# Cross-attention maxima moved into the two banks of the first feed-forward product, without unread matmuls

### What does this kernel compute?

```python
h1 = _ln(x, n1_g, n1_b)
x = _attn(h1, h1, q1, k1, v1, o1_w, o1_b, heads) + x        # 256 tokens, D=320, 20 heads
h2 = _ln(x, n2_g, n2_b)
x = _attn(h2, context, q2, k2, v2, o2_w, o2_b, heads) + x   # context: 77 x 192
h3 = _ln(x, n3_g, n3_b)
proj = h3 @ ff_w1 + ff_b1
a, g = jnp.split(proj, 2, axis=-1)                          # 1280 each
ff = a * jax.nn.gelu(g, approximate=False) @ ff_w2 + ff_b2
return ff + x
```

### Which lines change?

For the cross-attention maxima that steps 3 to 7 need, groups u = 0 to 3 are done at the end of the step before, and groups 4 to 7 in blocks T = 1, 2 and 3 instead of T = 2 to 6. All eight use the banks `ps_ff1`. Group 0 stands between ff1 of the last tile and ff2 of tile 7, group 1 before ff2 of tile 8, group 2 after it, group 3 after the first self-attention scores. The turn of the maxima moves from T=7 to T=4 and the turn of the context from T=1 to T=4. The first `values1` of a step now waits for all eight reductions. The two pairs of `unread` runs, four matmuls each, two at a step's end and two in its blocks T = 2 and 3, are left out there.

```diff
--- before.py
+++ after.py
@@ -213,12 +213,24 @@
 
         MAX2_AT_1 = {3: (0, 1), 4: (2, 3), 5: (4, 5), 6: (6, 7)}
 
+        EARLY2, EARLY2_REST, EARLY2_BANKS = 4, {1: (4,), 2: (5,), 3: (6, 7)}, (0, 0, 1, 0, 1, 0, 1, 0)
+
+        def early2(i):
+
+            return 2 < i < B
+
         def max2_at(i):
-            return MAX2_AT_1 if i == 1 else MAX2_AT
+            return EARLY2_REST if early2(i) else MAX2_AT_1 if i == 1 else MAX2_AT
+
+        def mt2_at(i):
+            return 4 if early2(i) else MT2_AT
+
+        def max2_banks(i, u):
+            return [ps_ff1[EARLY2_BANKS[u]]] * 2 if early2(i) else ps_f2
 
         def ctx_at(i):
 
-            return 1 if i > 2 else 3
+            return 4 if early2(i) else 1 if i > 2 else 3
 
         MAX_AT = {"v": (0,), "oproj": (1,), 3: (2,), 4: (3,), "q2": (4,), 5: (5, 6), 6: (7, 8), 7: (9,)}
 
@@ -904,7 +916,7 @@
 
                 on, tab = streams_of(i), ring(streams_of(i), before_of(i))
                 for T in range(NT):
-                    if T == MT2_AT and CROSS in on:
+                    if T == mt2_at(i) and CROSS in on:
                         max_row(1, i - 1, ps_f2[1])
                     if SELF in on and T:
                         exps1(T, i, tab["st", T][0])
@@ -1208,8 +1220,11 @@
 
 
                 (T0, nt), h = MAX2_PAIRS[u // 2], u % 2
+                early = early2(e + 1)
                 if u == 0:
-                    if not tail(on):
+                    if early:
+                        pe.wait_ge(ffp_done.sem, ffp_done.at(e - 2, NM - 1))
+                    elif not tail(on):
                         pe.wait_ge(out_ready.sem, out_ready.at(e - 2))
                         if SELF in on:
                             pe.wait_ge(qk_lo.sem, qk_lo.at(e + 1))
@@ -1218,7 +1233,11 @@
                         pe.wait_ge(v_copied.sem, v_copied.at(1))
                     pe.wait_ge(q2_spread.sem, q2_spread.at(e))
                     pe.wait_ge(k2_spread.sem, k2_spread.at(e))
-                if u >= 2:
+                if early and u == 1:
+                    pe.wait_ge(max2_red.sem, max2_red.at(e, 1))
+                if early and u == 2:
+                    pe.wait_ge(ffp_done.sem, ffp_done.at(e - 2))
+                if u >= 2 + early:
                     pe.wait_ge(max2_red.sem, max2_red.at(e, u - 1))
                 for T in range(T0, T0 + nt):
                     for q in range(KT):
@@ -1267,6 +1286,8 @@
                     pe.wait_ge(freed.sem, freed.at(i + step_offset, count))
 
                 pe.wait_ge(ffp_done.sem, ffp_done.at(i - 3))
+                if early2(i):
+                    pe.wait_ge(max2_red.sem, max2_red.at(i - 1))
                 if QKV in on:
                     pe.wait_ge(tr_lo[0].sem, tr_lo[0].at(i + 1))
                 return ps_pv[b]
@@ -1396,11 +1417,12 @@
                     if SELF in on and T:
                         scores1(T, i, take(tab, ("st", T), i))
                     if CROSS in on:
-                        if T in FILL_MAX2 and FFN in before_of(i) and SELF in on:
+                        if T in FILL_MAX2 and FFN in before_of(i) and SELF in on and not early2(i):
                             unread(FILL_MAX2[T], take_pv(0, 0, i, on, bank_of))
                         for u in max2_at(i).get(T, ()):
-                            maxima2(u, i - 1, on, ps_f2)
-                    if T == MT2_AT and CROSS in on:
+                            maxima2(u, i - 1, on, max2_banks(i, u))
+                    if T == mt2_at(i) and CROSS in on:
+                        pe.wait_ge(out_ready.sem, out_ready.at(i - 3))
                         max_turn(1, i - 1, ps_f2[1])
                     if T in qk_at(on)[0] and QKV in on:
                         qk(qk_at(on)[0][T], i + 1, on)
@@ -1549,6 +1571,8 @@
                 def tile(m):
                     if FFN in on:
                         ff1(m, i - 2, bank_of)
+                    if early2(i + 1) and m == NM - 1:
+                        maxima2(0, i, on, max2_banks(i + 1, 0))
                     if FFN in on and m > 1:
                         ff2(m - 2, i - 2, on)
 
@@ -1595,15 +1619,21 @@
                         transposes(0, i + 2, flat[take(tab, ("tr", 0), i)])
                     if m == TR2_AT and QKV not in on and CROSS in on:
                         transposes(2, i - 1, flat[take(tab, ("late", 2), i)])
+                if early2(i + 1):
+                    maxima2(1, i, on, max2_banks(i + 1, 1))
                 if FFN in on:
                     ff2(NM - 2, i - 2, on)
+                if early2(i + 1):
+                    maxima2(2, i, on, max2_banks(i + 1, 2))
                 if QKV in on:
-                    if FFN in on:
+                    if FFN in on and not early2(i + 1):
                         pe.wait_ge(ffp_done.sem, ffp_done.at(i - 2, NM - 1))
                         unread(FILL_MAX, ps_ff1[(NM - 2) % 2])
                     scores1(0, i + 1, take(tab, ("st", 0), i))
+                if early2(i + 1):
+                    maxima2(3, i, on, max2_banks(i + 1, 3))
                 if FFN in on:
-                    if QKV in on:
+                    if QKV in on and not early2(i + 1):
                         unread(FILL_FF, ps_ff1[(NM - 2) % 2])
                     ff2(NM - 1, i - 2, on)
 
@@ -2039,7 +2069,7 @@
                         phase_c(T)
                     if CROSS in on:
                         for u in max2_at(i).get(T, ()):
-                            reduce2(u, i - 1, ps_f2)
+                            reduce2(u, i - 1, max2_banks(i, u))
                     if QKV in on and CROSS in on and T == 1 and i <= 2:
                         tr_lo_part(0, i + 1, ps_t0)
                     if T in qk_at(on)[0] and QKV in on:
@@ -2228,6 +2258,8 @@
                 for m in range(5, NM):
                     if m == TR1_AT + 1 and NORM1 in on:
                         tr_lo_part(0, i + 2, flat[tab["tr", 0][0]])
+                    if m == NM - 1 and early2(i + 1):
+                        reduce2(0, i, max2_banks(i + 1, 0))
                     tile(m)
                     pairs_maxima(m)
                     if m == 5 and NORM1 in on:
@@ -2236,6 +2268,9 @@
                         normalise(2, i - 1, i, "late")
                     if m == TR2_AT and QKV not in on and CROSS in on:
                         tr_lo_part(2, i - 1, flat[tab["late", 2][0]])
+                if early2(i + 1):
+                    for u in range(1, EARLY2):
+                        reduce2(u, i, max2_banks(i + 1, u))
                 if FFN in on:
                     output(i - 2)
 
```

### What does the profiler show before the change?

The page is one execution under the profiler, slowest core; times in us unless marked ns, Lnnn a source line. Parts: engine busy times, 40 slices in busy tenths (PEclk is TensorE's granted clock), DMA queues, the critical chain, the costliest instruction groups (busy, mean ns, idle before and its releaser), DMA issues.

```text
span 694.8 us, 17476 instructions; the slowest of 8 cores (690.7 to 694.8 us)
## 1 busy us (share of the span) xinstructions
PE 597.1 (86%) x5964; PEld 423.1 (61%) x5964; DVE 450.5 (65%) x969; ACT 316.3 (46%) x473; POOL 182.7 (26%) x188
## 2 busy tenths in 40 slices
PE   4867766794789999999999999999999989987987
PEld 4624433352446775687567766776578657864876
DVE  4877967557778676777677757785777566332421
ACT  0234444464465337523762366336623672425232
POOL 5044036004421323131313221421231223231322
PEclk9956886798899999999999999999999999998999
DMA  8940040133104010411141113210221020101000
GB/s 243 329 156 7 1 109 19 35 72 82 49 7 110 25 44 32 105 31 30 45 101 34 30 45 90 46 29 27 73 63 29 26 48 13 30 20 25 2 20 20
DMA packets 36901, 40.02 MB, mean 58 GB/s; under 512 B 10584, under 2 KB 31616, under 8 KB 36432
## 3 DMA queue, kind: packets, MB, share of 16 engines
q1 hardware_dynamic: 34800, 29.73, 16.7%
q10 hardware_dynamic: 2016, 9.18, 4.0%
HBM read 16.50 MB, written 2.62 MB: 28 GB/s over the span
## 4 chain that ended last, share of the span: by engine, by line
PE 64%; DVE 16%; issue 8%; ACT 5%; DMA 3%; SPq 1%; POOL 1%; DVEq 1%; ACTq 0%; POOLq 0%
PE ps L1148 36%; PE ps L1383 9%; PE ps L1284 5%; DVE m_q L1966 3%; PE ps L1296 3%; PE ps L1202 2%; PE ps L1141 2%; PE ps L1256 2%; PE ps L1245 2%; ACT probs L865 1%; DMA probs<-in_v 1%; DVE o_c L1998 1%; DVE m_q L1975 1%; DMA k<-qk_h 1%; SPq L417 1%
## 5 line engine op out<-in xcount | busy, mean ns | idle before, releaser
L1148 PE MATMUL ps<-ah,w 128*128 128x256 f16 x960 | 155.9, 276 | 4.1 <-DVE ah L1891 2.3
L621 POOL TENSOR_TENSOR ff_l<-ff_g,ff_h 128x256 fp32r<-128x256 f32 x80 | 58.8, 735 | 257.3 <-ACT ff_h L901 257.1
L1148 PEld LDWEIGHTS ps<-ah,w 128*128 128x128 f16 x960 | 94.8, 99 | 25.1 <-issue 12.3
L1966 DVE TENSOR_REDUCE m_q<-ps 128x4 f32<-128x1024 f32 x80 | 95.4, 1216 | 19.0 <-PE ps L1202 18.0
L865 ACT ACTIVATE probs<-ps,sc 128x1024 f32<-128x1024 f32 x80 | 85.5, 1111 | 47.5 <-PE ps L1245 47.5
L1148 PE MATMUL ps<-al,w 128*128 128x256 f16 x320 | 88.3, 276 | 0.0
L891 ACT ACTIVATE ff_g<-ps,cvec,sc 128x256 f32<-128x256 f32 x80 | 45.1, 563 | 88.8 <-PE ps L1148 84.9
L2017 DVE SCALAR_TENSOR_TENSOR ff_g<-ps,cvec,ff_g 128x256 f32<-128x256 f32 x80 | 38.5, 482 | 70.7 <-ACT ff_g L891 66.9
L901 ACT ACTIVATE ff_h<-ff_g 128x256 fp32r<-128x256 f32 x80 | 33.3, 416 | 93.6 <-DVE ff_g L2017 91.6
L1383 PE MATMUL ps<-w_h,ff_h 128*128 128x320 f32 x160 | 55.7, 348 | 5.6 <-POOL ff_l L621 5.6
L1202 PE MATMUL ps<-k,q 63*128 63x256 f16 x320 | 34.5, 305 | 24.4 <-DVE m_q L1966 18.2
(11 more groups left out here) (192 smaller groups left out, 1238.1 us busy)
## 6 DMA issues: line engine op xcount, KB each, us to landing
w<-in_w ACTq DMA_DIRECT2D x3, 1152.0 KB, 23.2
o_c<-o_raw SPq DMA_DIRECT2D x16, 192.0 KB, 3.6
x_in<-in_x SPq DMA_DIRECT2D x8, 320.0 KB, 3.0
xb<-in_x SPq DMA_DIRECT2D x8, 320.0 KB, 3.0
out<-late SPq DMA_DIRECT2D x8, 320.0 KB, 2.2
q<-qk_h SPq DMA_DIRECT2D x16, 128.0 KB, 2.7
k<-qk_h SPq DMA_DIRECT2D x16, 128.0 KB, 2.1
o_c<-o_raw SPq DMA_DIRECT2D x16, 128.0 KB, 3.7
```

What stands on the lines that cost most here:

```text
L621: nc.gpsimd.tensor_tensor(ff_l[:, m % 2], ff_g[:, m % 2], ff_h[:, m % 2].bitcast(f32), ALU.subtract).then_inc(ffl_done.sem, 1)
L1148: last = mm(dst, lhs, rhs, start=(n == 0), stop=(n == len(pairs) - 1))
L1966: V.tensor_reduce(m_q[0][:, :, n, :], flat[s].rearrange("p (g k) -> p g k", k=N), AX.X, ALU.max, negate=True).then_inc(max_red.sem, 1)
```

### How fast was the old version?

| | before |
|---|---|
| time, median of 3 (lowest to highest) | 696.63 us (696.41 to 697.01) |
| profiled execution's own time | 696.34 us |
| its span on the slowest core | 694.8 us |
| TensorE busy | 597.1 us, 86% of the span |
| VectorE busy | 450.5 us, 65% |
| ScalarE busy | 316.3 us, 46% |
| GpSimd busy | 182.7 us, 26% |
| mean granted TensorE clock, slowest core | 0.935 of full speed |

### What happened to the run time?

Slower: a run takes 1.1% more time than it did.

The changed kernel took 704.58 us in the median, against 696.52 us of the kernel before: ratio 1.0106, 95% interval 1.0078 to 1.0134, so slower. One of its four executions (715.4 us) fell into a slower state that comes now and then whatever the kernel; the ratios in this document leave such executions out, the medians hold them. The profiled execution took 703.8 us, the span of its slowest core was 701.5 us (core 7), against 694.8 us before (core 0).

A forecast was written before the change was run, and what follows sets the result against it. TensorE was taken to bound the kernel where the change acts, only the blocks' exponentials on ScalarE coming near. A net gain of about 0.6 us a step over five steps gave 3 us, so 693.8 us, range 690.5 to 699.5.

The forecast's parts named there:

- Four unread runs go, 2.2 us of TensorE's work per step.: Per step: four runs of four unread matmuls removed, 0.54 us of TensorE each, 2.2 us for four.
- No change at the step's end.: At the step's end: four maxima groups (about 1.1 us) come in, two unread runs (1.1 us) go.
- The new waits give most of it back in the blocks, 0.6 us are left.: In the blocks: most of 2.2 us removed returns as new waits; net gain about 0.6 us a step, up to 1.2.
- the waits for the maxima and the context: In the blocks: first values product loses about 0.6 us to reductions, the second about 1.0 us to the context's VectorE steps.
- The 3 us of gain: Over five steps: net gain of about 0.6 us a step gives 3 us.
- the strongest way to slower: In the blocks: granted clock falls as in step 2, about 701 us; slower by over 0.2% had chance 0.23.
- The price of the fall: In the blocks: a fallen clock costs about 1.6 us a step, less the gain 1 us.

### Why was the prediction wrong?

**The outcome.** The change made the kernel 1.06% slower (704.58 against 696.52 us; 693.8 had been predicted, with 690.5 to 699.5 as the range). The main cause is that TensorE's granted clock fell to half, from 2.4 to 1.2 GHz, in the blocks of steps 6 and 7, on four cores in those of step 3, and behind the blocks of step 7. Counted as (1 - granted clock) x time and as a mean over the cores, 6.0 us of clock were lost between 256 and 562 us where the kernel before lost none, and 3.0 instead of 1.7 us from there to 630 us. A smaller part is waiting at full clock: step 7 is 0.8 to 1.0 us longer even where the clock stays full. Core 7, the slowest, was 8.7 us longer than the same core before: 1.6 us of that lie ahead of step 3, where the code is the same, 1.2 in step 6, 2.6 in step 7, 1.9 in step 8, and 1.5 behind the last cross scores, where one more stretch at half clock begins at 668 us.

What shows the clock as the cause is a pair of kernels with the change in steps 3 to 6 only. They differ in 23 matmuls per step whose result nobody reads, put into TensorE's pauses. With the pauses filled no clock was lost in these steps and the ratio to the kernel before was 1.0007 (0.9989 to 1.0025); with the pauses left open it was 1.0044 (1.0028 to 1.0061). With the whole change, filling the pauses brought the ratio from 1.0106 to 1.0055 only: step 7 kept its 1.0 us, and 4.9 us of clock were lost behind its blocks. Nor are the new pauses needed for the fall: the kernel before with only its unread matmuls taken out lost 5.3 us of clock between 256 and 562 us.

**"Four unread runs go, 2.2 us of TensorE's work per step."** The size is right (a run is 0.54 us), but what it was worth is not. The kernel before with only these matmuls taken out was at most 0.4 us faster in a step at full clock (71.3 us for step 5 instead of 71.4 to 71.7, 71.4 us for step 6 as before) and 0.49% slower over all. They stood in waits, above all one of 0.9 to 1.2 us for the low part of the last feed-forward tile, which becomes visible when they go. With the whole change, TensorE was busy 66.61 us of step 5 on core 7, and 68.27 us before: 1.66 us of work less, and its waits grew by 1.5 us.

**"No change at the step's end."** Off by 0.4 us. From the turn of the self-attention maxima to the scores of T=1 it took 6.18 us before (399.48 to 405.66, core 0) and 6.59 after (399.24 to 405.83, core 7). The four groups themselves cost no more than the two unread runs: with the self-attention scores between them they took 1.29 us, and the unread runs with the same scores 1.41. But the three feed-forward products that they now stand between took 1.08 us each, where two had taken 0.93 and one 1.04, so 0.35 us more, and 0.2 us passed ahead of the first group.

**"The new waits give most of it back in the blocks, 0.6 us are left."** The net size held in steps 4 and 5, in part by luck. The blocks of step 5 from T=1 to the first cross scores took 12.92 us instead of 13.43, so 0.51 us less: TensorE was busy 2.2 us less in them, as expected, and idle 1.7 us more, where 1.6 had been expected. But the waits for the maxima and the context, expected at 0.6 and 1.0 us, measured 0.89 and 1.10, a third one of 0.90 us for an exponential was missing from the sum, and 1.2 us of small waits that had stood there before was missing too; the errors cancelled. With the 0.4 us lost ahead of them, about 0.1 us per step was left, and it doesn't show: steps 4 and 5 were 71.1 to 71.2 and 71.5 us after, 71.1 to 71.2 and 71.4 to 71.7 before. The 3 us of gain never existed. And the five steps are not alike: in step 7, which has no queries and keys of a next sequence to prepare, the waits cost 0.8 to 1.0 us more than the removed work gave, at full clock. With the context turned in T=3 instead of T=4 the wait for it went and 0.9 us more of waiting for exponentials took its place, so ScalarE's exponentials stand close behind.

**The step that failed in the forecast is the one on the clock.** The sum that gave 693.8 us priced every step at full clock. The fall was named as the strongest way to slower, at about 701 us, and slower as a whole was given 23%. That the blocks of step 2, which hold no unread matmuls, had run at a clock of 0.67 was evidence at hand and should have carried the forecast: the change removes exactly these matmuls and adds three pauses of 0.9 to 1.1 us within 6 us, and each fall in the blocks of steps 3, 6 and 7 began behind the first of these pauses and ahead of the third. The price of the fall was set at 1.6 us in each of five steps, less the gain. As a mean over the cores, the measured losses were 0.8, 0.1, -0.1, 1.4 and 2.5 us in steps 3 to 7, and 1.3 us in step 8, outside the code that changed. So two of the five steps did not fall at all, and what made 701 us too low is step 7, with its waits at full clock on top, and what came behind it.

The Trainium skill, page "TensorE: Matmul & The Clock Gate", section "A second HAM failure mode: psum-queue depth-cycling", tells of a kernel in which TensorE "micro-idles between MM groups frequently enough that HAM oscillates" between the two clocks (HAM is its name for the block that gates TensorE's clock). The trace agrees: none of the three pauses is longer than 1.1 us, matmuls stand between them, and the clock went to half and back in the blocks of step 6 on all eight cores.

**What stays open.** Steps 4 and 5 hold the same three pauses and kept the full clock on every core, while step 3 fell on four cores of eight. Behind the blocks of step 7 the code is that of the kernel before, and every kernel has the same pause of 2.0 us there, 15 us behind the first cross scores. The kernel before keeps the clock at it on all eight cores, the changed kernel falls behind it on all eight, and the kernel with the change in steps 3 to 6 and its pauses filled on four of eight. So the pauses alone do not decide whether the clock falls, and the runs do not show what else does.

### What carries over to other kernels?

Matmuls whose result nobody reads may be what holds the clock. Before counting them as work to remove, see what TensorE would wait for in their place: if it is a wait, little is gained, and a stretch at half clock that follows can cost a microsecond or more. A change that opens pauses in TensorE's stream needs its price taken at both clocks, over the steps behind it as well; and filling exactly the new pauses is a cheap test, as what is still lost at full clock (here 1.0 us in step 7) is the price of waiting, and what comes back is that of the clock. Look also at whether every stage has the same work to cover a new wait: step 7 had less than steps 3 to 6.

### What did the runs show of the hardware?

- Length at half clock comes in levels. Step 8, from cross scores to cross scores, took 65.4, 67.0 or 68.5 us (and 69.8 to 71.0 on some cores) in kernels whose code is the same there; in the filled kernel limited to steps 3 to 6, the cores at 65.4 us had no clock lost between 562 and 630 us, and those at 68.5 had 3.4 us; the cores at 67.0 us in the kernel before had 1.7 us. So 1.7 us of clock lost cost about 1.5 us of time there. In step 6 of the changed kernel it cost 1.0 to 1.3 us.
- A short pause costs the clock only sometimes, and the work behind it pays. The three pauses of 0.9, 0.9 and 1.1 us (0.8 instead of the second 0.9 in step 7) came with a fall on four cores of eight in step 3, on none in steps 4 and 5, on eight in step 6 and on seven in step 7. On core 7 in step 6 the 2 us in which TensorE was busy for 0.68 us still read 1.00, the next 2 us read 0.59, and the values product behind the second pause took 1.93 us instead of 1.07.
- Filling pauses of 0.9, 0.9 and 1.1 us with 6, 8 and 9 matmuls of 256 columns, about 0.11 us each, kept the clock at 1.00 in all of steps 3 to 6 on eight of eight cores, and made these steps no more than 0.4 us longer than the changed kernel's at full clock.
